# An exact recurrence in integer links: x's byte pass on VectorE in place of ScalarE

**Trace summary.** How to read it: one execution, slowest core, us unless ns; L and a number is a source line. 1 busy time by engine, 2 the same in 40 slices (tenths; PEclk the granted TensorE clock), 3 DMA queues, 4 the chain that set the end, 5 groups by cost and what they waited for, 6 DMA issues and landing times. The chain is left out here.

```text
span 521.0 us, 4585 instructions; the slowest of 8 cores (516.3 to 521.0 us)
## 1 busy us (share of the span) xinstructions
PE 313.3 (60%) x1417; PEld 226.6 (44%) x1417; DVE 458.7 (88%) x627; ACT 389.1 (75%) x771; POOL 125.6 (24%) x94
## 2 busy tenths in 40 slices
PE   0283874747634567875866857822956834789154
PEld 0272763746534454553643634622543621446013
DVE  0989898999995799999899899995896887899995
ACT  0089788797586879887987997883997999886160
POOL 0513124141116132131131131104232111700600
PEclk9996795986775677975986976875995987699775
DMA  8200000000000000000000000000000000000000
GB/s 212 98 1 1 0 1 0 0 2 1 0 2 0 0 1 1 1 0 0 1 1 0 1 0 1 2 0 0 0 1 1 0 1 0 20 1 1 0 0 20
DMA packets 2040, 4.85 MB, mean 9 GB/s; under 512 B 480, under 2 KB 1120, under 8 KB 1888
## 3 DMA queue, kind: packets, MB, share of 16 engines
q1 hardware_dynamic: 2016, 4.56, 3.2%
HBM read 4.30 MB, written 0.26 MB: 9 GB/s over the span
## 5 line engine op out<-in xcount | busy, mean ns | idle before, releaser
L540 ACT ACTIVATE x_links<-x_links 128x383 f32<-128x383 f32 x176 | 89.1, 525 | 13.2 <-POOL x_links L345 13.2
L384 PE MATMUL x_prod<-ones,bias_in 128*128 128x512 f32 x44 | 34.1, 775 | 97.4 <-POOL diag L261 69.8
L345 POOL TENSOR_SCALAR x_links<-x_links 128x1016 f32<-128x1016 f32 x22 | 35.1, 1595 | 202.3 <-DVE x_links L732 111.5
L742 DVE TENSOR_REDUCE h_sums<-h_links 128x8 f32<-128x3064 f32 x22 | 72.4, 3332 | 0.1
L440 PE MATMUL side<-hs_all,wT 128*128 128x512 f32 x96 | 54.3, 680 | 23.4 <-ACT gate L573 15.9
L384 PEld LDWEIGHTS x_prod<-ones,bias_in 128*128 128x128 f32 x44 | 10.9, 248 | 108.4 <-POOL diag L261 74.3
L508 ACT ACTIVATE x_grid_part<-x_prod 128x512 f32<-128x512 f32 x44 | 28.3, 647 | 31.4 <-PE x_prod L388 31.4
L732 DVE TENSOR_TENSOR_SCAN x_links<-keep,x_grid_part 128x1024 f32<-128x1024 f32 x22 | 50.2, 2284 | 0.0
L732 DVE TENSOR_TENSOR_SCAN h_links<-keep,h_grid_part 128x1024 f32<-128x1024 f32 x22 | 49.1, 2272 | 1.1 <-ACT h_grid_part L508 1.1
L515 ACT COPY x_links<-x_prod 128x512 f32<-128x512 f32 x44 | 37.8, 869 | 8.1 <-PE x_prod L395 7.2
L508 ACT ACTIVATE h_grid_part<-h_prod 128x512 f32<-128x512 f32 x44 | 26.4, 599 | 22.1 <-PE h_prod L388 19.7
(11 more groups left out here) (193 smaller groups left out, 998.0 us busy)
## 6 DMA issues: line engine op xcount, KB each, us to landing
hs_all<-in_xT_all SPq DMA_DIRECT2D x1, 2048.0 KB, 11.5
gate<-in_w_ffn SPq DMA_DIRECT2D x1, 576.0 KB, 12.5
gate<-in_x_rep SPq DMA_DIRECT2D x1, 352.0 KB, 4.4
gate<-in_wx_rep SPq DMA_DIRECT2D x1, 256.0 KB, 3.5
gate<-in_wh_rep SPq DMA_DIRECT2D x1, 256.0 KB, 5.8
xT_own<-in_xT_own SPq DMA_DIRECT2D x1, 256.0 KB, 12.7
x_own<-in_x_own SPq DMA_DIRECT2D x1, 256.0 KB, 2.6
out<-x_own SPq DMA_DIRECT2D x2, 128.0 KB, 1.7
```

The costliest lines, as they stand in the source:

```text
L345: nc.gpsimd.tensor_scalar(minus_slots(c)[:, rows, 0:P - 1], prefix_slots(c)[:, rows, 0:P - 1], -1.0, 1.0, ALU.mult, ALU.mult).then_inc(neg ...
L384: nc.tensor.matmul(out, bias_in[:, :], ones[:, :], start=True, stop=False)
L540: nc.scalar.activation(row, row, ACT.Copy, accum_out=sums[X][:, n:n + 1]).then_inc(x_rows_summed, 1)
L742: return v.tensor_reduce(sums[H][:, rows], links[H][:, rows, 0:CHAIN - 1], AX.X, ALU.add)
```

**Timings so far.**

| | us |
|---|---|
| median of 3 runs | 526.22 (522.71 to 528.53) |
| profiled execution, its time | 522.79 |
| its span, from first to last instruction, slowest core | 521.0 |
| VectorE (DVE) busy | 458.7 (88%) |
| ScalarE (ACT) busy | 389.1 (75%) |
| TensorE matmul (PE) busy | 313.3 (60%) |
| GpSimd (POOL) busy | 125.6 (24%) |

**Task.**

```python
xw = einsum('ntd,dh->nth', x, Wx) + b
step: h = tanh(xw_t + h @ Wh)                 # T = 32 steps, N = 128, D = H = 128
s = act_qdq(hs)                               # 16 bits, scale by the tensor's peak
up   = act_qdq(s @ lpbq_dequant(w_up).T)      # weights of 4 bits, blocks of 32
gate = act_qdq(s @ lpbq_dequant(w_gate).T)
sig  = fixed_qdq_u16(sigmoid(gate))
o = act_qdq(act_qdq(gate * sig) * up)
out = x + o @ lpbq_dequant(w_down).T
```

**Patch.** The byte pass `make_x_odd` is taken out of ScalarE's list, where it followed the second low copy of each half of x, and put into VectorE's list, behind each of the two scans of x's prefix. It reads and writes the same 512 bytes of each partition. Its form changes from an activation with a scale to a multiplication with a following maximum.

```diff
@@ ScalarE
-            def make_x_odd(u, i):
-                act.wait_ge(low_copied[X], G * u + PAIR * (i + 1))
-                rows, late_links = row_parts(PARTS)[i], slice(P // 2, P)
-                nc.scalar.activation(x_last_bytes(I8)[:, rows, late_links], x_last_bytes(U8)[:, rows, late_links],
-                                     ACT.Copy, scale=-128.0).then_inc(x_made_odd, 1)
...
-            for i, half in enumerate(HALVES):
+            for half in HALVES:
                 for part in (x_grid, x_low):
                     for g in half:
                         part(0, g)
-                make_x_odd(0, i)
...
-                    if more_x:
-                        make_x_odd(t + 1, i)
@@ VectorE
+            def make_x_odd(u, i):
+                dve.wait_ge(low_copied[X], G * u + PAIR * (i + 1))
+                rows, late_links = row_parts(PARTS)[i], slice(P // 2, P)
+                v.tensor_scalar(x_last_bytes(I8)[:, rows, late_links], x_last_bytes(U8)[:, rows, late_links],
+                                -128.0, -128.0, ALU.mult, ALU.max).then_inc(x_made_odd, 1)
...
             for t in range(EXACT):
                 prefix_sums(X, t, 0)
+                make_x_odd(t, 0)
                 dve.wait_ge(quarters_ready, t + 1)
                 spread(v, H, h_quarters[:, :, first_rows], first_rows).then_inc(h_diag_ready, 1)
                 spread(v, H, h_quarters[:, :, late_rows], late_rows).then_inc(h_late_diag_ready, 1)
                 prefix_sums(X, t, 1)
+                make_x_odd(t, 1)
                 for i in range(PARTS):
                     prefix_sums(H, t, i)
```

**Effect.** Run time went up by 1.2%.

| | before | changed |
|---|---|---|
| median, us | 524.69 (522.71 to 528.53, 4 runs) | 531.04 (529.29 to 531.63, 4 runs) |
| ratio to before | 1 | 1.0116 (95% interval 1.0076 to 1.0156) |
| profiled execution: time, span of the slowest core, us | 522.79, 521.0 | 529.29, 527.5 |
| mean span of the eight cores, us | 518.8 | 526.5 |
| VectorE busy, us | 458.7 | 475.4 |

The account below looks back on a forecast made before the run. VectorE was taken to set the pace in the eleven exact steps. +5.2 us in four steps, -0.7 us in one waiting for the fold and -2.5 us in seven gave +2 us: 528 us, range 521 to 539 us.

Parts of the forecast that it names:

- The sum: Whole kernel: +5.2 us in four steps, -0.7 us in one of them, -2.5 us in seven, together +2 us.
- this term: Second byte pass, before h's scans: adds 0.65 us a step, less where h's copies or the fold set the end.
- The cost of a pass: One byte pass of 512 elements on VectorE: 0.65 us by the spread's rate, 14.3 us in all.
- The rival: A byte pass costs VectorE 1.93 us, as on ScalarE: about 542 us; no chance of its own given.
- The first pass falls into the wait for the quarters: Between first x scan and spread, seven steps: VectorE's average 1.6 us wait for TensorE's quarters takes in the first pass.
- the seven steps that had the wait: Steps where VectorE waits for the quarters: both passes together give about -0.4 us a step, -2.5 us in all.
- -1.0 us in each of six: Before the spread: x products up to 1.9 us earlier remove the wait, and the first pass's 0.65 us replaces it.
- the seventh, which keeps its wait: The one of seven waiting steps without earlier x products: the first pass falls into its wait, the second adds 0.65 us.
- ScalarE's freed 42.5 us give little more: ScalarE's relief of 42.5 us brings little further gain, because the fold starts from h's copies, which follow the spread.
- the 0.7 us taken off for a step that waits for x's fold anyway: Among the four steps without a quarters wait: about 0.7 us less in one that then waits for ScalarE's fold.
- the four steps without a wait for the quarters: Four of eleven exact steps: both passes add in full, 4 x 1.3 = 5.2 us, less about 0.7 us.

**Why the prediction was right in direction and short in size.**

The forecast was 528 us in a range of 521 to 539 us; 531.04 us lies in it. The likeliest outcome by the forecast, a change within 1% (57%), did not come, but the next, slower by over 1% (33%), though the interval of the ratio, 1.0076 to 1.0156, does not settle on which side of 1% the change lies. The sum had +2 us, the medians gave +6.3 us and the mean span of the cores +7.6 us.

- **The main cause is the second byte pass on VectorE, in front of the two scans of h.** VectorE sets the pace of the exact steps and waited for nearly nothing there (1.1 us in all), so the pass stands nearly in full: the way from the second x scan to the h scans grew from 2.32 to 2.90 us a step, 5.8 us in ten steps. With this pass alone on VectorE the kernel took 1.0104 of the time before, with both passes 1.0116. With TensorE kept busy by spare matmuls, taking this pass back to ScalarE lowered the mean span of the cores by 6.1 us. The forecast had this term about right, 0.65 us a step.
- **The cost of a pass**, 0.65 us by the rate of the spread, was right: it holds VectorE's queue for 0.69 us, though its row shows 1.01 us. The rival, a pass as dear as ScalarE's 1.93 us and 542 us in all, did not come.
- **The first pass falls into the wait for the quarters, which ScalarE's relief shortens.** Right as a mechanism: that wait fell from 11.1 to 0.3 us on the slowest core. The size was overstated. In the seven steps that had the wait, the way from scan to spread fell by 3.9 us (25.2 to 21.2 us, mean of the cores), where -1.0 us in each of six was forecast, -6 us. The waits had been read on the slowest core; the mean of the cores was 9.2 us. The sum slipped here too: it took -2.5 us for all seven steps, but -0.35 us in six and +0.65 us in the seventh, which keeps its wait, make -1.5 us, and the whole +3 us. The relief is real: with both passes on VectorE and a spare pass of ScalarE in the old places the kernel took 4 us more.
- **The failed step is "ScalarE's freed 42.5 us give little more" and the 0.7 us taken off for a step that waits for x's fold anyway.** The fold was treated as a fixed end that hides VectorE's delay. It starts behind h's copies, and these wait for TensorE, which idles longer once the relief lets it finish sooner and the first pass holds up the spread. In step 1 its idle time there went from 1.59 to 2.55 us, its granted clock from 1.00 to 0.50, h's grid products from 0.39 to 0.63 us, and the step grew by 2.7 us (34.2 to 36.9, mean of the cores), where the two passes were to cost 1.3 us at most. In step 3, the other of these that waits for x's fold, the wait stayed at 6.0 us and the step grew by 1.2 us, so no delay was hidden there either. Step 9 grew by 1.5 us in place of shrinking by 0.4; with TensorE kept busy it grew by 0.7. Together the four steps without a wait for the quarters grew by 7.4 us where +4.5 was forecast.
- **The spread behind the first pass was a term that the sum did not have.** It grew by 0.12 us a step, 1.2 us in ten steps.
- **That the clock does this was tested.** With the first pass alone on VectorE the kernel took 1.0076 of the time before (1.0032 to 1.0120); with seven spare matmuls a step in TensorE's wait added, 0.9958 (0.9911 to 1.0006), and the products were back at 0.40 us. Either half of the move lowers the clock by itself: in step 1 some or all of the products ran at the lower clock on one core before, on seven with the byte pass left out on both engines (the relief alone), on six with both passes on VectorE and a spare pass on ScalarE (the delay alone), and on all eight with both passes moved. The same matmuls in the kernel before were not tried, and it has the lower clock in other steps, so they do not show that the first pass is free. In the kernel with both passes moved the same matmuls lowered the mean span by 1.9 us, and the timed ratio, 1.0102 against 1.0116, does not resolve it. A part of the gain of either kernel is not the clock's: in step 4 a conflict between VectorE and GpSimd fell out otherwise (last section): with both passes moved on three more of the eight cores, 1.8 us of the mean in the way from h's scans to its fold, half a microsecond of it given back at x's fold, and with the first alone on one, 0.6 us. In the changed kernel itself it fell out the better way on one core of eight, 0.6 us of the mean, and in the kernel before on none.
- **Moving 42.5 us off ScalarE bought little, since ScalarE was not the pace.** With the byte pass left out on both engines the kernel took 0.9964 of the time before (0.9911 to 1.0017), no measurable gain. The costs of the moves do not add up: the mean span grew by 5.7 us with the first pass alone, 6.5 us with the second and 7.6 us with both. In part the second pass hides the late h copies that the first makes the h scans wait for, about 1.1 of the 4.6 us that are missing; the rest is spread over the other pieces.

What stays open: why the spread grew by 0.12 us a step behind the first pass, 1.2 us in all. It does so where the spread follows the pass directly, 2.9 us behind the start of the x scan; where it starts over 3.0 us behind it, it takes 2.27 us as before. GpSimd's negation of x's links runs beside it in both cases, so whether that has a part is not shown.

**What to carry to other kernels.**

A pass moved to the pacing engine is priced by its place in that engine's list: ahead of a wait it can be free, ahead of work that is already ready it costs all of its queue time, even if the engine that gives it up is relieved of far more, as the 42.5 us of ScalarE show here. A step that "waits for another engine anyway" hides a delay only if that engine's chain does not begin behind the delay. Relieving a third engine can lengthen TensorE's idle gap and halve its clock, so after such a change the granted clock at the first products behind the gap is to be read, and a few spare matmuls in the gap, put into the kernel before as well, show what it is worth.

**What the runs showed of the hardware.**

The same strided pass over 512 single bytes a partition takes 1.93 us on ScalarE and 1.01 us on VectorE, by its row; the engine's next row follows after 0.69 us on VectorE, and on ScalarE after about 1.5 us (66.42 to 67.96 us in the kernel before).

GpSimd and VectorE hold each other up. GpSimd's negation of x's links takes 1.6 us beside the spread, but 2.25 us where it starts inside VectorE's byte pass, longer by nearly the pass itself. In step 1 of the changed kernel it delays nothing, as GpSimd then stands idle for 8.16 us until VectorE's h scans:

```profile
67.45 2.25 POOL L345 TENSOR_SCALAR x_links<-x_links 128x1016 f32<-128x1016 f32 x1 [9.67 <-DVE x_links L722]
77.86 1.57 POOL L345 TENSOR_SCALAR x_links<-x_links 128x1016 f32<-128x1016 f32 x1 [8.16 <-DVE h_links L722]
```

Larger is a conflict in step 4, on all eight cores of the kernel before and seven of the changed one: VectorE's four passes over the tokens take 7.26 us if GpSimd's 4.1 us product lies beside them (changed kernel, VectorE and then GpSimd):

```profile
194.05 7.26 DVE L878 TENSOR_SCALAR hs_all<-hs_all 128x1024 f32<-128x1024 f32 x4
```

```profile
194.22 1.91 POOL L345 TENSOR_SCALAR x_links<-x_links 128x1016 f32<-128x1016 f32 x1 [8.16 <-DVE h_links L722]
196.07 4.09 POOL L261 TENSOR_TENSOR diag<-mask,x_piece 128x2048 fp32r<-128x2048 f32 x1
```

On four cores of the changed kernel with spare matmuls they take about 2.5 us, and GpSimd's negation 3.78 us in place of 1.91:

```profile
193.55 2.46 DVE L880 TENSOR_SCALAR hs_all<-hs_all 128x1024 f32<-128x1024 f32 x4
```

```profile
193.71 3.78 POOL L345 TENSOR_SCALAR x_links<-x_links 128x1016 f32<-128x1016 f32 x1 [8.68 <-DVE h_links L724]
```

The Trainium skill, page "SBUF — State Buffer", section "Who interferes with whom", has GpSimd and VectorE's two-port forms share a pair of ports that one of them holds for a whole instruction while the other is blocked. By that rule, these rows agree: VectorE's passes are longer by 4.8 us beside a product of 4.1 us, or GpSimd's negation by 1.9 us beside passes of 2.5 us. Which form the byte pass runs in, no run here shows.
